# Decoder layer on eight cores: an explicit list of steps, banks and evicting engines

## The chip, the cores and the metric

The kernel runs as one program on the eight cores of one Trainium2 chip. Each core does its own part and the cores exchange nothing. A time is the device time in microseconds of the slowest core. One profiled execution gives the rows shown here; the other times are unprofiled executions.

## The reference

One decoder layer over `x` (4, 512, 512), with a context of (4, 512, 256). Three blocks follow each other, and each ends in a layer norm of `x + block(x)`:

```
attn:  16 heads of 32, causal softmax(q k^T / sqrt(32)) v, then @ w_o
xattn: query, key = ctx @ Wq^T + bq, ctx @ Wk^T + bk
       a = softmax(query key^T);  x_m = x @ a^T
ffn:   gate, up = bitlinear(x, w_gate), bitlinear(x, w_up)
       y = fwht(silu(gate) * up);  out = bitlinear(y, w_down)
bitlinear: rows scaled by 128 / absmax, rounded, clipped to [-128, 127];
       weights divided by their mean |w|, rounded, clipped to -1, 0, 1
fwht:  Walsh-Hadamard transform over the 2048 values of a row, / sqrt(2048)
```

## The kernel before

Two cores share one batch entry. Each core owns 256 of its 512 rows, as two tiles of 128, called slots `s` = 0 and 1. Slot 0 sees 256 keys and slot 1 sees 512. The 16 heads are handled in four groups `g` of four heads `j`.

All work of TensorE, VectorE and ScalarE comes from one list that `layer_steps` writes (line 129). An entry is a name with its indices, a PSUM bank or none, and a part number. Each of the three engines walks through the whole list and does, for each entry, what its own program has under that name. So the list fixes the order on each engine, and also the order in which a bank is used: a bank has one semaphore that TensorE raises when it is filled (`full`) and one that the evicting engine raises (`emptied`), and `Order.after` turns a name into the count to wait for. TensorE waits until the bank's previous content is emptied before it fills it again.

The names, in the order of the computation:

- `x_split`, `wv_split`, `w_split`, `wx_split`, `ctx_split`: operands are split in a high and a low part, for products of three terms (`three_terms`, lines 776 to 778). `k`, `q` (by group), `v` (by tile of rows), `xproj`, `energy`: such products. `k_out`, `q_out`: ScalarE writes the high part, VectorE the low part.
- `ms(g, s, j)`: the scores of four heads go to the banks of `QUAD` = W0, W1, M0, M1; TensorE does all four at the entry of head 0 (lines 842, 845). VectorE takes each head's negated maximum (616), ScalarE its exponentials and their sum (485).
- `pt(g, s, n)`: transposes of the exponentials (855). Slot 0 has two of them for each group and VectorE copies them out (629); slot 1 has four and ScalarE copies them out (502).
- `sums_inv` (622), `od(g, s)`: probabilities times v, with the inverse sums spread by four more matmuls (865, 869); ScalarE copies the inverses out (494) and VectorE multiplies (`o`, 640).
- `e_norm` (612), `aT` (827, 505): the cross attention, normalized and transposed.
- `abs(k, q)`: ScalarE sums |w| of a quarter of weight k (gate, up, down; 461). `total`, `scale`, `tern(k, q)`: VectorE rounds a quarter to -1, 0, 1 in two instructions (657, 658).
- `wo` (881), `add` (666), `x1T` (886, 509), `xm` (891), `xadd` (677 to 683), `x_quant` (690 to 696), `x2qT` (897), `x_factors`, `factor`: projection, residual, cross attention, residual, rounding, for each slot.
- `gate`, `up` (910), `scaled` (713), `silu` (526), `inner` (725), `h1` (917, 531), `t2` (922, 536), `h2` (927, 540): each for a slot and one of four pieces of 512 columns. `h1`, `t2`, `h2` are the transform in two Hadamard products with a transpose between them; ScalarE copies all three out, the last into `y2` in SBUF.
- `y_max` (729) takes a piece's largest magnitude from `y2`. `y_quant` (736 to 755) is a chain of VectorE: five small instructions, then for each piece a scaling into int16 (746) and a cast to bf16 (753), then two small ones. `yT` (934, 544), `down(s, half)` (942), `out` (761, 763), `out_norm` (769).

The list before is written group by group, mostly with banks taken in turn from rings of two. Slot 0 goes ahead of slot 1, up to the gate products of slot 0 ahead of `xm` of slot 1.

SyncE issues all loads (lines 366 to 402). It loads w_o once `k` and `q` of the last group are filled (393, 394), and the four quarters of w_down in two pairs, after all `tern` of gate and after all `tern` of up, as they use the same memory (398 to 402). GpSimd does three low parts of the v weights and the small powers of the layer norms.

Of the kernel before, what the change touches and what calls it, by code (L numbers as in the profile page):

```python
# [125 lines left out]
QUAD = (W0, W1, M0, M1)  # L126


def layer_steps():
# [33 lines left out]
    for c in range(KD):  # L163
        do(("x_split", c), ("wv_split", c), ("w_split", c))
        if c < KD // 2:
            do(*[it[c:c + 1] for it in v + kq])
        else:
            do(*[it[c:c + 1] for it in kq])
            if c == KD - 1:
                do(("wx_split",), ("k_out", 0), ("q_out", 0), ("ctx_split",))  # L170
            do(*[it[c:c + 1] for it in v])


    turns[s_ring] = turns[o_ring] = 1
    do(item("k", 1, bank=W0), item("q", 1, bank=W1), item("xproj", 0, ring=s_ring), ("k_out", 1), item("xproj", 1, ring=s_ring), ("q_out", 1))
    do(ms(0, 0), ("abs", 0, 0), item("energy", 0, ring=s_ring), one("k", 2), item("energy", 1, ring=s_ring), ("e_norm", 0), ("sums_inv", 0, 0))
    do(one("q", 2), ("k_out", 2), ("e_norm", 1), item("energy", 2, ring=s_ring), ("q_out", 2), item("energy", 3, ring=s_ring))
    do(ms(0, 1), pt(0, 0, 0), pt(0, 0, 1), ("e_norm", 2), ("e_norm", 3), ("abs", 0, 1), one("k", 3), one("q", 3), ("k_out", 3), ("q_out", 3))
    do(("sums_inv", 0, 1), one("od", 0, 0), ms(1, 0), ("o", 0, 0), pt(0, 1, 0), pt(0, 1, 1), ("abs", 0, 2), pt(0, 1, 2), pt(0, 1, 3), ("sums_inv", 1, 0), ms(2, 0))
    do(one("od", 0, 1), pt(1, 0, 0), pt(1, 0, 1), ("abs", 0, 3), ("o", 0, 1), one("aT", 0), ("sums_inv", 2, 0), ms(3, 0), one("od", 1, 0), pt(2, 0, 0), pt(2, 0, 1), ("o", 1, 0))  # L180
    do(one("total", 0), ("scale", 0), ("sums_inv", 3, 0), one("od", 2, 0), ms(1, 1), pt(3, 0, 0), pt(3, 0, 1), ("o", 2, 0), ("abs", 1, 0), ("tern", 0, 0), one("od", 3, 0))
    do(one("aT", 1), ("sums_inv", 1, 1), ("o", 3, 0), ("tern", 0, 1), one("aT", 2), one("aT", 3))
    do(pt(1, 1, 0), pt(1, 1, 1), ms(2, 1), ("abs", 1, 1), pt(1, 1, 2), pt(1, 1, 3), ("tern", 0, 2), one("wo", 0, parts=NG))
    do(one("od", 1, 1), ("add", 0), ("sums_inv", 2, 1), ("o", 1, 1), pt(2, 1, 0), pt(2, 1, 1), ms(3, 1), ("abs", 1, 2), ("tern", 0, 3), one("x1T", 0), pt(2, 1, 2), pt(2, 1, 3))
    do(one("od", 2, 1), one("xm", 0), ("o", 2, 1), ("abs", 1, 3), ("xadd", 0), ("sums_inv", 3, 1), one("total", 1), ("scale", 1), ("tern", 1, 0), pt(3, 1, 0), pt(3, 1, 1), pt(3, 1, 2), pt(3, 1, 3))
    do(("x_quant", 0), ("tern", 1, 1), one("od", 3, 1), item("x2qT", 0, ring=s_ring), ("silu_table",), ("x_factors", 0), ("o", 3, 1), ("tern", 1, 2), one("wo", 1, parts=NG), ("abs", 2, 0), ("tern", 1, 3), ("add", 1))
    do(item("factor", 0, ring=s_ring), one("x1T", 1), ("abs", 2, 1))


    def h1(s, n):  # L190
        return item("h1", s, n, ring=s_ring)

    def t2(s, n):
        return item("t2", s, n, bank=O0 if s == 0 else (O0, M0)[n % 2])

    def h2(s, n):
        return item("h2", s, n, bank=O1 if s == 0 else (O1, M1)[n % 2])

    def yT(s, n):
        return item("yT", s, n, ring=s_ring)  # L200

    turns[wide] = turns[m_ring] = 1
    g, up = ({(s, n): it for s in range(SLOTS) for n in range(NS) for it in [item(kind, s, n, ring=ring)]}
             for kind, ring in (("gate", wide), ("up", m_ring)))
    do(g[0, 0], ("scaled", 0, 0), g[0, 1], ("silu", 0, 0), ("abs", 2, 2), up[0, 0])
    do(("scaled", 0, 1), ("silu", 0, 1), one("xm", 1), ("inner", 0, 0), ("abs", 2, 3), up[0, 1], h1(0, 0), ("xadd", 1), g[0, 2], up[0, 2])
# [800 lines left out]
```

## Time and profile before

| | us |
|---|---|
| median of 3 executions | 187.83 |
| lowest, highest | 186.92, 187.85 |
| the profiled execution, device time | 186.6 |
| its slowest core, first to last instruction | 184.8 |
| spans of the eight cores | 181.1 to 184.8 |

| engine | busy us | share of the span | instructions |
|---|---|---|---|
| TensorE, matmuls | 145.2 | 79% | 1254 |
| TensorE, weight loads | 116.0 | 63% | 1254 |
| VectorE | 112.3 | 61% | 234 |
| ScalarE | 101.4 | 55% | 201 |
| GpSimd | 7.6 | 4% | 17 |

The profile's page cuts the span into 40 slices of 4.6 us, with busy shares and the granted TensorE clock in tenths:

```profile
PE   7958999698796765599592697394998999969980
DVE  1345451626943464796519008998397678997982
ACT  4265562474857594577739434263666346745330
PEclk9999999799699997869969569969999999996999
```

A digit is the share of the slice in which an engine was busy; 9 stands for 90% or more. A matmul's busy time includes its pipeline, so a full row doesn't mean that the array is at its peak.

### The profile page before, as it was taken

What the parts mean: (1) busy time and instruction counts of PE and PEld (TensorE: products, weight loads), DVE (VectorE), ACT (ScalarE), POOL (GpSimd) and SP (SyncE); (2) the same over time, 40 slices, a digit from 0 to 9 for tenths busy, and PEclk for the clock granted to TensorE, in tenths of its full rate; (3) what the DMA queues carried; (4) which work ended last, traced back from release to release, by engine and by line L of the source; (5) the groups of instructions that cost most, each with busy time, mean ns of one, the idle gap of its engine ahead of it and who ended that gap; (6) DMA issues with size and microseconds to landing.
All of it is one profiled execution on the core that took longest, in us unless ns stands there. A gap on an engine that the chain in (4) does not pass through costs nothing.

```text
span 184.8 us, 3325 instructions; the slowest of 8 cores (181.1 to 184.8 us)
## 1 busy us (share of the span) xinstructions
PE 145.2 (79%) x1254; PEld 116.0 (63%) x1254; DVE 112.3 (61%) x234; ACT 101.4 (55%) x201; POOL 7.6 (4%) x17
## 2 busy tenths in 40 slices
PE   7958999698796765599592697394998999969980
PEld 7746887485584654376271536144598999859770
DVE  1345451626943464796519008998397678997982
ACT  4265562474857594577739434263666346745330
POOL 0024100000000000000000002000010000000011
PEclk9999999799699997869969569969999999996999
DMA  5899899997006300000000750001900000000003
...
DMA packets 5054, 20.58 MB, mean 111 GB/s; under 512 B 816, under 2 KB 1072, under 8 KB 3376
## 3 DMA queue, kind: packets, MB, share of 16 engines
...
q14 instruction: 4, 0.03, 0.0%
...
## 4 chain that ended last, share of the span: by engine, by line
PE 49%; DVE 23%; ACT 12%; issue 6%; DMA 5%; SPq 2%; POOLq 0%; POOL 0%; ACTq 0%; DVEq 0%
PE bank L910 6%; DMA w_raw<-w_qk 5%; PE bank L891 5%; PE bank L776 4%; PE bank L777 4%; PE bank L778 4%; DVE rounded L657 4%; PE bank L865 4%; PE bank L942 4%; ACT exps L485 3%; PE bank L842 3%; ACT absolute L461 3%; PE bank L855 3%; PE bank L927 3%; PE bank L917 3%
## 5 line engine op out<-in xcount | busy, mean ns | idle before, releaser
L485 ACT ACTIVATE exps<-bank,neg_max 128x256 f32<-128x256 f32 (+1 forms) x32 | 18.1, 580 | 11.3 <-DVE neg_max L616 8.8
L616 DVE TENSOR_REDUCE neg_max<-bank 128x1 f32<-128x256 f32 (+1 forms) x32 | 15.6, 550 | 11.7 <-PE bank L845 11.7
L865 PE MATMUL bank<-probsT,v_sb 128*32 128x128 f32 x192 | 8.6, 323 | 13.9 <-ACT probsT L502 9.3
L855 PE MATMUL bank<-ident,exps 128*128 128x128 f32 x96 | 14.4, 296 | 4.0 <-ACT e_sb L476 2.0
L865 PEld LDWEIGHTS bank<-probsT,v_sb 128*32 128x32 f32 x192 | 6.0, 126 | 16.1 <-issue 13.7
L855 PEld LDWEIGHTS bank<-ident,exps 128*128 128x128 f32 x96 | 11.5, 150 | 6.0 <-ACT probsT L502 2.5
L776 PE MATMUL bank<-xT_lo,wqkv_hi 128*128 128x512 f32 (+1 forms) x32 | 11.9, 370 | 1.2 <-DVE wqkv_lo L559 1.2
L502 ACT COPY probsT<-bank 128x512 f32<-128x512 f32 x16 | 8.8, 602 | 5.1 <-PE bank L855 5.1
L777 PE MATMUL bank<-xT_hi,wqkv_lo 128*128 128x512 f32 (+1 forms) x32 | 11.4, 356 | 0.0
L778 PE MATMUL bank<-xT_hi,wqkv_hi 128*128 128x512 f32 (+1 forms) x32 | 11.2, 351 | 0.0
L559 DVE TENSOR_TENSOR wqkv_lo<-w_raw,wqkv_hi 128x1024 fp32r<-128x1024 f32 (+1 forms) x5 | 5.6, 1120 | 7.9 <-ACT wqkv_hi L445 7.8
L927 PE MATMUL bank<-hadamards,y1T 128*128 128x128 f32 x64 | 9.8, 309 | 0.4 <-ACT y1T L536 0.4
L927 PEld LDWEIGHTS bank<-hadamards,y1T 128*128 128x128 f32 x64 | 8.8, 216 | 0.7 <-ACT y L540 0.6
L461 ACT ACTIVATE absolute<-down_raw 128x2048 bf16<-128x2048 f32 x4 | 7.6, 1907 | 2.8 <-DMA down_raw<-down 2.8
L891 PE MATMUL bank<-aT,x1T 128*128 128x512 f32 x16 | 9.1, 725 | 0.0
L881 PE MATMUL bank<-wo_raw,oT 128*128 128x512 f32 x16 | 8.9, 712 | 0.0
L917 PE MATMUL bank<-hadamards,inner 128*128 128x128 f32 x64 | 8.7, 279 | 0.0
L526 ACT ACTIVATE gated<-scaled 128x512 f32<-128x512 f32 x8 | 5.0, 626 | 6.4 <-DVE scaled L713 6.4
L910 PE MATMUL bank<-x2qT,up_t 128*128 128x128 bf16 x128 | 8.5, 219 | 0.0
L776 PEld LDWEIGHTS bank<-xT_lo,wqkv_hi 128*128 128x128 f32 x32 | 6.6, 206 | 2.8 <-DVE wqkv_lo L559 1.8
L910 PE MATMUL bank<-x2qT,gate_t 128*128 128x128 bf16 x128 | 8.3, 219 | 0.0
L910 PEld LDWEIGHTS bank<-x2qT,up_t 128*128 128x128 bf16 x128 | 7.7, 98 | 0.6 <-issue 0.6
(152 smaller groups left out, 338.2 us busy)
## 6 DMA issues: line engine op xcount, KB each, us to landing
gate_raw<-gate SPq DMA_DIRECT2D x4, 1024.0 KB, 18.0
up_raw<-up SPq DMA_DIRECT2D x4, 1024.0 KB, 19.7
down_raw<-down SPq DMA_DIRECT2D x4, 1024.0 KB, 7.6
...
wo_raw<-w_o SPq DMA_DIRECT2D x1, 1024.0 KB, 6.3
...
```

Source lines behind the costliest of these rows:

```text
L461: act.activation(absolute[min(k, 1)][:], raw[k][q], ACT.Abs, accum_out=abs_sum[:, k, q:q + 1]).then_inc(summed, 1)
L485: act.activation(exps[s][:, j, :], src[:, 0:Q if s == 0 else T], ACT.Exp, bias=neg_max[:, g, s, j:j + 1], accum_out=sums_of[:, g, s, j:j + ...
L616: dve.tensor_reduce(neg_max[:, g, s, j:j + 1], src[:, 0:Q if s == 0 else T], AX_X, ALU.max, negate=True).then_inc(max_ready, 1)
L776: pe.matmul(out, lhs[0], rhs[1], start=start, stop=False)
L777: pe.matmul(out, lhs[1], rhs[0], start=False, stop=False)
L778: return pe.matmul(out, lhs[0], rhs[0], start=False, stop=stop)
L855: ins = pe.transpose(out[:, at:at + P], exps[s][:, j, pos * P:(pos + 1) * P], ident[:])
L865: pe.matmul(out[DH * j:DH * (j + 1), 0:P], v_sb[:, pos, head * DH:(head + 1) * DH], probsT[s][:, j, pos * P:(pos + 1) * P], start=pos == 0 ...
L891: ins = pe.matmul(out[:, :], x1T[:, c, s * P:(s + 1) * P], aT[:, c, :], start=c == 0, stop=c == TT - 1)
L910: ins = pe.matmul(out[:, j * P:(j + 1) * P], weight[:, c, (4 * n + j) * P:(4 * n + j + 1) * P], x2qT[:, s, c * P:(c + 1) * P], start=c == ...
L917: ins = pe.matmul(out[:, j * P:(j + 1) * P], inner[:, n, j * P:(j + 1) * P], h128, start=True, stop=True)
L927: ins = pe.matmul(out[:, j * P:(j + 1) * P], y1T[:, n % 2, j * P:(j + 1) * P], h16, start=True, stop=True)
```

## The change

The list is rewritten entry by entry with a bank for each entry, from the last chunk of the k, q, v products on; the rings and the helper functions of the phases are gone. Steps of both slots are interleaved: slot 1 goes ahead of slot 0 in each group's attention, `q` of group 2 comes first and `k`, `q` of group 3 later, all `tern` of up stand ahead of `x_quant 0`, both `xm` ahead of the first gate product. Which engine copies a `pt` out is a set: 15 on VectorE and 9 on ScalarE (before 8 and 16). VectorE takes the maxima of two heads in one instruction over two neighbouring banks, at the entry of the odd head, and ScalarE's exponentials of either wait for it. The transformed row stays in PSUM: `y_max` reads the bank, `y_scale` makes the factor, ScalarE rounds from the bank into int16 (`y_round`, which empties the bank), and VectorE clips and casts (`y_cast`). The int16 rows have a buffer for each slot. SyncE waits for every `v`, `k` and `q` before it loads w_o. Both halves of `down` wait for the copied `yT`.

The core of the diff; of the list's 53 new lines a part is shown, and the remaining ones have the same form:

```diff
+DVE_TURNS = {(0, 0, 0), (0, 0, 1), (0, 1, 0), (0, 1, 1), (0, 1, 2), (0, 1, 3), (1, 1, 1), (1, 1, 2), (1, 1, 3), (2, 0, 0), (2, 0, 1), (2, 1, 0), (2, 1, 1), (2, 1, 2), (2, 1, 3)}
...
+    do(v[3][3:4], v[1][3:4], v[0][3:4], at(O0, "q", 2), ("q_out", 2), v[2][3:4], at(M1, "ms", 0, 1, 3))
+    do(at(M0, "ms", 0, 1, 2), at(W1, "ms", 0, 1, 1), at(W0, "ms", 0, 1, 0), ("sums_inv", 0, 1), at(S0, "xproj", 0))
+    do(at(S1, "xproj", 1), at(M1, "k", 1), ("k_out", 1), at(W1, "q", 1), ("q_out", 1), ("abs", 0, 0))
+    do(at(S1, "energy", 0), at(O0, "energy", 1), at(M0, "ms", 0, 0, 2), at(W0, "ms", 0, 0, 0), at(M1, "ms", 0, 0, 3))
+    do(at(W1, "ms", 0, 0, 1), at(S0, "energy", 2), at(S1, "energy", 3), ("abs", 0, 1), at(O0, "pt", 0, 1, 1))
+    do(at(M0, "pt", 0, 1, 2), at(O1, "pt", 0, 1, 3), at(O0, "pt", 0, 1, 0), at(W1, "ms", 1, 1, 1))
...
+    do(at(O0, "od", 1, 0), at(S1, "pt", 2, 1, 0), ("abs", 1, 2), at(S0, "pt", 2, 0, 1), at(M1, "ms", 3, 1, 3))
+    do(at(W1, "ms", 3, 1, 1), at(M0, "ms", 3, 1, 2), at(W0, "ms", 3, 1, 0), at(S1, "pt", 2, 0, 0), ("o", 1, 0))
+    do(("tern", 0, 1), at(S0, "od", 2, 1), ("tern", 0, 2), at(O1, "wo", 0, parts=4)[0:1], at(O0, "od", 2, 0))
...
+    do(at(S0, "total", 1), ("scale", 1), ("sums_inv", 3, 0), at(O1, "wo", 0, parts=4)[2:3], at(W0, "aT", 3))
+    do(at(M0, "pt", 3, 0, 1), ("tern", 1, 0), ("tern", 1, 1), at(O0, "pt", 3, 0, 0), at(S0, "od", 3, 1), ("o", 3, 1))
+    do(at(O0, "od", 3, 0), ("o", 3, 0), ("tern", 1, 2), at(S1, "wo", 1, parts=4)[2:3], ("add", 0), ("tern", 1, 3))
+    do(at(M1, "aT", 1), ("silu_table",), ("add", 1), at(M0, "aT", 2), at(O1, "wo", 0, parts=4)[3:4], at(W1, "aT", 0))
+    do(at(O1, "x1T", 0), at(S1, "wo", 1, parts=4)[3:4], at(M1, "xm", 0), at(M0, "x1T", 1), ("abs", 2, 0), ("xadd", 0))
+    do(("x_quant", 0), ("x_factors", 0), ("abs", 2, 1), at(O0, "xm", 1), at(S1, "x2qT", 0), ("xadd", 1), ("abs", 2, 2))
+    do(("scaled", 0, 0), at(M0, "factor", 0), ("abs", 2, 3), ("silu", 0, 0), at(S0, "gate", 0, 0), ("x_quant", 1))
...
+    do(("y_max", 0, 3), at(O1, "h2", 0, 0), at(O0, "t2", 0, 2), at(W0, "h1", 1, 2), at(M0, "h1", 1, 3), ("y_scale", 0))
+    do(("y_max", 1, 0), ("y_max", 1, 1), at(S0, "h2", 0, 1), at(O0, "t2", 0, 3), at(M0, "h2", 0, 2))
...
+    do(at(O1, "down", 0, 1, parts=4)[3:4], at(O0, "yT", 1, 1), at(W1, "yT", 1, 2), at(M0, "yT", 1, 3))
+    do(at(W0, "down", 1, 1, parts=4)[0:1], at(M1, "down", 1, 0, parts=4)[0:3], ("out_norm", 0))
+    do(at(M1, "down", 1, 0, parts=4)[3:4], ("out", 1, 0), ("out", 1, 1), ("out_norm", 1))
+    do(at(W0, "down", 1, 1, parts=4)[1:4])
...
-            wait_full(sp, ("k", NG - 1))
-            wait_full(sp, ("q", NG - 1))
+            for t in range(TT):
+                wait_full(sp, ("v", t))
+            for g in range(NG):
+                wait_full(sp, ("k", g))
+                wait_full(sp, ("q", g))
...
-                    act.wait_ge(max_ready, maxes.after(name))
+                    act.wait_ge(max_ready, maxes.after((*name[:3], j // 2 * 2 + 1)))
...
-                if kind == "h2":
-                    s, n = name[1:]
-                    wait_full(act, name)
-                    act.copy(y2[:, s, n * 512:(n + 1) * 512], src[:, :]).then_inc(emptied[bank], 1)
+                if kind == "y_round":
...
+                    act.wait_ge(y_scale_ready, s + 1)
+                    act.activation(y2_steps[s][:, n * 512:(n + 1) * 512], ps[at][:, :], ACT.Copy,
+                                   scale=row[:, s, 7:8]).then_inc(emptied[at], 1)
...
-                    dve.tensor_reduce(neg_max[:, g, s, j:j + 1], src[:, 0:Q if s == 0 else T], AX_X, ALU.max,
-                                      negate=True).then_inc(max_ready, 1)
+                    dve.tensor_reduce(neg_max[:, g, s, j - 1:j + 1], every_bank[:, QUAD[j - 1]:QUAD[j] + 1, 0:Q if s == 0 else T],
+                                      AX_X, ALU.max, negate=True).then_inc(max_ready, 1)
...
-                    wait_emptied(dve, ("h2", s, n))
-                    dve.tensor_reduce(y_abs[:, s, n:n + 1], y2[:, s, n * 512:(n + 1) * 512], AX_X, ALU.max,
+                    wait_full(dve, ("h2", s, n))
+                    dve.tensor_reduce(y_abs[:, s, n:n + 1], ps[bank_of[("h2", s, n)]][:, :], AX_X, ALU.max,
...
+                if kind == "y_cast":
...
+                    dve.tensor_scalar(y2q[:, s, cols], y2_steps[s][:, cols], QB - 1.0, None, ALU.min).then_inc(y2q_ready, 1)
```

## Rows read from the trace of the kernel before

**Rows 1.** Cores: span and mean granted TensorE clock of the slowest.

```profile
core 4: 184.8 us, clock 0.916
```

**Rows 2.** Windows: length, busy PE, PEld, DVE, ACT, POOL; PEclk, DMA share, GB/s.

```profile
34.06:127.64 93.58, 68.50 (x598) 48.42 (x599) 55.53 (x118) 55.57 (x127) 0.97 (x2) 0.85 0.24 84
127.64:179.68 52.04, 48.45 (x530) 44.16 (x527) 40.77 (x94) 29.12 (x49) 1.54 (x4) 0.97 0.11 42
179.68:184.80 5.12, 0.00 (x0) 0.00 (x0) 1.66 (x4) 0.00 (x0) 0.74 (x2) 0.97 0.27 102
...
139.20:155.50 16.30, 16.29 (x218) 16.21 (x219) 12.54 (x25) 8.58 (x16) 0.00 (x0) 1.00 0.01 2
```

**Rows 3.** The chain that ended last, by engine.

```profile
PE 49%; DVE 23%; ACT 12%; issue 6%; DMA 5%; SPq 2%; POOLq 0%; POOL 0%; ACTq 0%; DVEq 0%
```

**Rows 4.** The same chain in order of time: start, length, engine and line.

```profile
52.65 0.23 PE bank L778
...
62.32 1.08 PE bank L865 x32
...
68.51 1.04 PE bank L855 x8
...
105.83 5.44 PE bank L891 x8
...
130.49 3.50 PE bank L891 x8
...
142.40 0.89 PE bank L910 x16
...
151.40 0.45 PE bank L922 x4
...
153.63 0.99 PE bank L927 x8
...
171.01 3.49 PE bank L942 x32
```

**Rows 5.** Timeline, TensorE: start, length, engine, line; from one `ms` to the next step.

```profile
83.65 0.51 PE L842 MATMUL bank<-qk_lo,qk_hi 32*128 32x512 f32 x4
...
85.00 1.04 PE L855 MATMUL bank<-ident,exps 128*128 128x128 f32 x8
```

**Rows 6.** Timeline around one long stall and of the chain on VectorE.

```profile
99.86 1.92 ACT L461 ACTIVATE absolute<-up_raw 128x2048 bf16<-128x2048 f32 x1
...
102.22 1.10 ACT L502 COPY probsT<-bank 128x512 f32<-128x512 f32 x2
103.47 1.94 PE L865 MATMUL bank<-probsT,v_sb 128*32 128x128 f32 x32 [5.40 <-ACT probsT L502]
...
118.52 1.28 DVE L657 TENSOR_SCALAR rounded<-up_raw,w_scale 128x2048 int16<-128x2048 f32 x1
...
126.34 0.69 DVE L666 TENSOR_TENSOR x_own<-bank,x_own 128x512 f32<-128x512 f32 x1
```

**Rows 7.** Groups by form: busy us, mean ns of one, idle before, releaser.

```profile
L485 ACT ACTIVATE exps<-bank,neg_max 128x512 f32<-128x512 f32 x16 | 10.8, 687 | 5.2 <-DVE neg_max L616 5.2
L616 DVE TENSOR_REDUCE neg_max<-bank 128x1 f32<-128x512 f32 x16 | 9.9, 683 | 7.0 <-PE bank L845 7.0
...
L616 DVE TENSOR_REDUCE neg_max<-bank 128x1 f32<-128x256 f32 x16 | 5.7, 418 | 4.7 <-PE bank L845 4.7
...
L729 DVE TENSOR_REDUCE y_abs<-y 128x1 f32<-128x512 f32 x8 | 5.2, 682 | 1.3 <-ACT y L540 1.0
L629 DVE COPY probsT<-bank 128x512 f32<-128x512 f32 x8 | 5.1, 684 | 2.3 <-PE bank L855 2.3
...
L540 ACT COPY y<-bank 128x512 f32<-128x512 f32 x8 | 4.7, 584 | 4.7 <-PE bank L927 4.7
...
L746 DVE TENSOR_SCALAR y_steps<-y,row 128x512 int16<-128x512 f32 x8 | 3.7, 482 | 0.1
```

**Rows 8.** DMA issues: KB each, median us from issue to landing.

```profile
down_raw<-down SPq DMA_DIRECT2D x4, 1024.0 KB, 7.6
...
wo_raw<-w_o SPq DMA_DIRECT2D x1, 1024.0 KB, 6.3
```

More of the change, by code:

```diff
@@ L145, in do, with at @@
             work.extend(w if isinstance(w, list) else [(w, None, 0, 1)])
+    def at(bank, *name, parts=1):
+        return item(*name, bank=bank, parts=parts)
     def ms(g, s):
@@ L170, in layer_steps @@
                 do(("wx_split",), ("k_out", 0), ("q_out", 0), ("ctx_split",))
[L171 to L206, printed above, removed]
@@ L210, in layer_steps @@
-    do(g[1, 3], ("scaled", 1, 3), h2(0, 1), up[1, 3], t2(0, 2), ("silu", 1, 3), h1(1, 2), ("inner", 1, 3), ("tern", 2, 2), ("tern", 2, 3), ("y_max", 0, 1), h2(0, 2), t2(0, 3), h1(1, 3), ("y_max", 0, 2))
-    down = [[item("down", s, 0, bank=(W0, M0)[s], parts=NS), item("down", s, 1, bank=(W1, M1)[s])] for s in range(SLOTS)]
-    do(h2(0, 3), t2(1, 0), t2(1, 1), ("y_max", 0, 3), ("y_quant", 0), h2(1, 0), h2(1, 1), t2(1, 2), t2(1, 3), yT(0, 0), yT(0, 1))
-    do(("y_max", 1, 0), ("y_max", 1, 1), h2(1, 2), h2(1, 3), yT(0, 2), yT(0, 3), ("y_max", 1, 2), ("y_max", 1, 3))
@@ new lines, in layer_steps @@
+    do(("y_round", 0, 0), at(W1, "h2", 1, 1), ("y_round", 0, 2), ("y_round", 0, 1), at(S1, "t2", 1, 3))
+    do(at(M0, "h2", 1, 2), ("y_cast", 0, 0), ("y_cast", 0, 1), ("y_round", 0, 3), at(W0, "yT", 0, 0), ("y_cast", 0, 2))
+    do(at(O1, "yT", 0, 1), at(S0, "h2", 1, 3), at(W0, "yT", 0, 2), at(O0, "yT", 0, 3), ("y_max", 1, 2))
+    do(("y_cast", 0, 3), ("y_max", 1, 3), ("y_scale", 1), at(S1, "down", 0, 0, parts=4)[0:2], ("y_round", 1, 0))
+    do(("y_round", 1, 1), ("y_cast", 1, 0), ("y_cast", 1, 1), at(O1, "down", 0, 1, parts=4)[0:1])
@@ L316, in decoder_layer @@
     psum = ExitStack()
-    ps = [psum.enter_context(nc.psum_tensor(f"bank{k}", [P, 512], F32)) for k in range(8)]
+    every_bank = psum.enter_context(nc.psum_tensor("banks", [P, 8, 512], F32))
+    ps = [every_bank[:, k, :] for k in range(8)]
     sem = nc.alloc_semaphore
@@ L494, in _ @@
                     act.copy(o_inv[:, s * P:(s + 1) * P], src[:, P:2 * P]).then_inc(inv_copied, 1)
-                if kind == "pt" and name[2] == 1:
-                    g, s, j = name[1:]
+                if kind == "pt" and name[1:] not in DVE_TURNS:
+                    g, s, n = name[1:]
                     wait_full(act, name)
@@ L938, in _ @@
                     wait_ternary(pe, 2, range(4))
-                    if half == 0:
-                        wait_emptied(pe, *[("yT", s, n) for n in range(part * NS // parts, (part + 1) * NS // parts)])
+                    wait_emptied(pe, *[("yT", s, n) for n in range(part * NS // parts, (part + 1) * NS // parts)])
                     for n in range(part * FT // parts, (part + 1) * FT // parts):
```

70 lines of the change are left out of this document (44 added, 26 removed).

## Prediction, made before the changed kernel was built or timed

> **What bounds the kernel now.** I read the cores first: the slowest spans 184.8 us at a mean clock of 0.916, so TensorE stood at its lower level for a good part [rows 1]. Then the windows by stage. From the first scores at 34.06 to the first gate product at 127.64, TensorE was busy for 68.5 of 93.6 us at a clock of 0.85; no other engine reached 60% there. From there to the last `down` it was busy for 48.5 of 52.0, at 0.97, and the last 5.12 are the tail behind it [rows 2]. So the first of these stages holds the loss, 25.1 us of idle TensorE, and no engine is full: it is the order. The chain is about half TensorE, then VectorE, ScalarE and 6% "issue", which is waiting that nothing explains, some 11 us [rows 3]. The timeline shows the pattern: at 99.86 ScalarE takes up an `abs` of 1.92 us that nobody needs, the copies of two `pt` start only at 102.22, and TensorE, next in its list at `od`, stood 5.40 us. From 118.52 on the second kind: three `tern` of up follow `x_quant 0` on VectorE, and `add 1` comes only at 126.34 [rows 6].
>
> **What TensorE has to do.** The change leaves its products alone, so I add them up at the pitches of the chain at full clock, three per product of 512 columns at 0.23 each [rows 4]:
> - a `k` is 12 of these, 2.76; a `q` half of it, 1.4; an `energy` 0.69
> - an `ms` of slot 1 is 1.35, the distance of two starts [rows 5]; of slot 0, with half the columns, I estimate 1.0
> - two `pt` 1.04 less their overlap, so 0.47 each; an `aT`, `x1T` or `t2` 0.45; an `od` of slot 1 is 1.08 and about 0.2 for the sums, 1.3; of slot 0 0.8 (estimate)
> - an `xm` 3.50; a part of `wo` is two such instructions of eight, 0.9; a `gate` or `up` 0.89; an `h1` or `h2` 0.97; a `down` 3.49 / 2 [rows 4]; a `yT` 0.24 (estimate: four half-width transposes).
>
> From 34.06 to 127.64 stand 2 k, 2 q, 4 energy, 8 ms, 24 pt, 8 od, 4 aT, 8 parts of wo, 2 x1T, 1 xm and 0.5 of small ones: 5.5 + 2.8 + 2.8 + 9.4 + 11.3 + 8.4 + 1.8 + 7.2 + 0.9 + 3.5 + 0.5 = 54.1. It was busy for 68.5, so the low clock and unfilled pipelines took 14.4, or 0.57 for each idle us. The stage behind: 16 x 0.89 + 16 x 0.97 + 8 x 0.45 + 8 x 0.24 + 7.0 = 42.3, with 0.5 of small ones 42.8, and before also the second `xm`.
>
> **The new order, walked through.** I follow the new list entry by entry, each step at its pitch, late only where its input or its bank is.
> Up to 20 us nothing changes: loads end that stage. Then `q 2` and `ms(0, 1)` are put ahead of `xproj`, so TensorE reaches the end of `q 1` at 34.9 with 2.8 us more done than before at 34.06. Left until the first gate product: 54.1 + 3.5 (the second `xm` now comes first) - 2.8 = 54.8.
> Some times of the walk, so that it can be followed: the four exponentials of `ms(0,1)` end at 31.8, while TensorE does `xproj` and `k 1`; `ms(0,0)` starts at 36.3; `pt(0,1,1)` at 38.8, after `energy 1` is out of O0; `ms(1,1)` at 41.5; `k 2` 43.4, `k 3` 49.5, `q 3` 54.6 to 56.0; `ms(2,1)` 53.2, `ms(3,1)` 65.1, `ms(3,0)` 72.4; `wo 0` starts at 68.2 and, a part at a time between the others, ends at 84.7; `xm 0` 87.9 to 91.4, `xm 1` 92.5 to 96.0. On VectorE the maxima of `ms(1,1)` run 42.9 to 45.4 and those of `ms(3,1)` 66.8 to 69.2; `x_quant 0` ends at 95.8.
> Waits of TensorE over 0.2 us in the walk: `pt(0,1,0)` for O0, copied by VectorE, 0.6; `pt(2,1,1)` for `o(0,0)`, 0.5; `pt(2,1,2)` for `o(1,1)`, 0.4; `od(2,0)` for the copy of `pt(2,0,0)`, which on VectorE stands behind the two paired maxima of `ms(3,1)`, 1.1; `pt(3,1,0)` for its bank 0.5; `wo 0` for `o(3,0)` 0.3; `x1T 0` for `add 0`, behind `tern(1,2)` of 2.0 on VectorE, 1.3; the second `xm` for ScalarE's copy 0.6; gate for the copy of `x2qT` 0.7; ten smaller together 1.8. That is 7.8. Gate starts at 34.9 + 54.8 + 7.8 = 97.5 in place of 127.64.
> From there to the last `down` the walk finds 0.7 of waits, mainly `h2(1,2)` for a bank that `y_round` empties: 97.5 + 42.8 + 0.7 = 141.0. The tail is the same code: 5.1, so 146.1.
>
> **What a walk leaves out.** The lower clock: 7.8 + 0.7 idle us at 0.57 give 4.9. Hand-overs: of the 11 us of issue in the chain I keep 3, as the new chain lies mostly on TensorE (bounds 0 and 11). Sum 154.0. The profiled execution took 186.6 against a span of 184.8, so 1.8 outside: 155.8; and it lies 1.2 below the median of the runs shown, 187.83. So **157**.
>
> **The edits one by one.**
> - Maxima in pairs: 418 ns at 256 columns and 683 at 512 give 1.04 ns a column, so a pair of slot 1 takes 1.21 and of slot 0 0.68 [rows 7]. VectorE saves 16 x 0.15 = 2.4. The first exponential of a pair waits 0.53 or 0.27 longer; an exponential takes 0.69 and hides the next one. It is in the walk.
> - `pt` on 15 to 9: VectorE gets 7 x 0.68 = 4.8, ScalarE loses 7 x 0.58. Over the stage both stay under 85% in the walk; the price is the 1.1 us above.
> - The row in PSUM: `y_quant`'s eight scalings of 0.48 leave VectorE (3.9); ScalarE's eight copies turn into eight `y_round`. This form is not in the trace: between 0.58 (a copy) and 0.69 (with an operand for each row) [rows 7]; I take 0.62. It now lies between the factor and `yT`: the first one ready costs 0.6 in place of 0.48. Eight banks are held for the factor, which costs `h2(1,2)` 0.3 and hardly more, since `down` waits for the same factor; with the cover gone it were two `h2`, 2 us. The max from PSUM is bounded by 683 (PSUM) and 682 (SBUF), so nothing. The Trainium skill, page "VectorE: DVE Perf Modes", section "The TRN2 errata", says that a VectorE instruction pays 120 cycles of 0.96 GHz with a PSUM source and 58 with one in SBUF; by this estimate `y_max` would lose 8 x 0.065 = 0.5 us, which the two maxima of 682 and 683 ns don't show.
> - SyncE's queue: w_o goes out once `q 3` is filled, in the walk at 56.0, and lands 6.3 later [rows 8]; its first use is at 68.2, so 5.9 of slack, and `x_own` behind it is needed later still. `down`'s pairs follow `tern(0,3)` at 78.2 and `tern(1,3)` at 88.5; with 7.6 a transfer, two at a time 10, the last is there by 98.5, and its `abs` stands at 99.2. GpSimd's powers keep their order and their cover, two VectorE instructions.
> - The longer wait lists cost no time where all is long done. TensorE's queue behind `down` part 0 of the second half holds only `down` and `yT`.
>
> **Rivals.**
> 1. *The walk holds, with its surcharge*: 157, own range 149 to 163. For it: from 139.2 to 155.5 the old list already kept TensorE busy for 16.29 of 16.30 at a clock of 1.00, where steps of both slots are interleaved [rows 2]. Chance 0.64.
> 2. *Late items on queues in order*: twelve `abs` of 1.93 still stand in ScalarE's list between copies. If half of them meet a copy that TensorE waits for, as at 99.86, 6 x 1.93 = 11.6: 169, and with the clock (0.57 each) up to 175. I write 170. For it: the 5.40 above. Against it: more entries stand between an `abs` and the next use. Chance 0.22.
> 3. *The walk without any surcharge*: 146.1 + 3.0 = 149. Chance 0.05.
> 4. *Nothing is gained*: the pieces on VectorE depend on each other in any order: 188. Against it: `tern` of up needs only its total. Chance 0.03.
> 5. *Slower, by the clock*: if TensorE stays at 1.2 GHz from 34.9 on, its steps stretch as `xm` did, 5.44 against 3.50 [rows 4], by 0.55 of 97.6 = 53.7; with 152 for the rest 206. It decides from two thirds of that work at the lower level. The stretch with a clock of 1.00 came with TensorE full, and the new order fills it. Chance 0.04. The Trainium skill, page "TensorE: Matmul & The Clock Gate", says in "What's actually happening" that the throttled clock is the default and activity releases it; by that, a fuller TensorE goes against this rival.
>
> The remaining 0.02 lies below 148. Faster by over 0.5% (about what a measurement of this kernel can tell from no change) is 1, 2, 3 and the rest, 0.93; the same 0.03; slower 0.04. The range 149 to 173 holds nearly all of 1, half of 3 and two thirds of 2.
>
> **What would show it.** VectorE's instructions 234 - 16 + 7 - 8 = 217 and ScalarE's 201 - 7 = 194. First gate product at 97 to 105; TensorE idle before it, from 34.9, under 14 us in place of 25; mean clock over 0.95; paired maxima 1.21 and 0.68; `y_round` 0.58 to 0.69; w_o landed before the first `wo`; last `down` to the end 5.1. The forecast is wrong where the gate starts after 112, where the clock stays under 0.92, or where waits of TensorE for copies behind an `abs` exceed 5 us.

## The result, and the profile after

| | before | after |
|---|---|---|
| median of 4 executions, us | 187.54 | 148.88 |
| lowest, highest | 186.92, 187.85 | 148.18, 149.78 |
| ratio, 95% interval | | 0.794 (0.788 to 0.801) |
| profiled execution, device time | 186.6 | 148.2 |
| its slowest core, first to last instruction | 184.8 | 146.4 |
| spans of the eight cores | 181.1 to 184.8 | 144.9 to 146.4 |

The change takes 20.5% off. The forecast was 157, so 8 us too long, and the median lies 0.1 below the lower end of the range, 149. Executions in which one die (four of the eight cores) ran for a stretch at a lower clock than the other are left out of the times below, 10 of 11 and 5 of 6 of them in two kernels of experiments 1 and 3; where that leaves a kernel with one or two, its number stands with that count.

The kernel's page after: span, engines and the rows that answer to the page of before.

```profile
span 146.4 us, 3328 instructions; the slowest of 8 cores (144.9 to 146.4 us)
...
PE 130.4 (89%) x1254; PEld 106.0 (72%) x1254; DVE 112.8 (77%) x217; ACT 97.4 (67%) x194; POOL 7.5 (5%) x17
...
PE   7898299999979899999899969889999999989940
...
DVE  0345386466889888998999999899979989986761
...
PEclk9999999999999999999999999999999999999995
...
PE 52%; DVE 23%; DMA 8%; issue 6%; ACT 5%; SPq 2%; POOL 1%; POOLq 0%; DVEq 0%; ACTq 0%
```

VectorE does the same amount of work as before (112.8 against 112.3 us) and TensorE the same instructions, at 130.4 us of busy time against 145.2. Behind the fifth slice the row of PE has no digit under 6 until the tail, and the clock stays in its top tenth. The windows of the slowest core, with the columns of [rows 2], cut at the end of `q 1`, at the first gate product and at the last `down`:

```profile
35.83:97.90 62.07, 57.26 (x580) 39.44 (x579) 56.11 (x109) 50.94 (x115) 0.97 (x2) 1.00 0.49 152
97.90:140.80 42.90, 42.38 (x522) 41.03 (x520) 36.69 (x83) 26.91 (x47) 1.53 (x4) 1.00 0.01 4
140.80:146.40 5.60, 0.02 (x1) 0.00 (x0) 2.08 (x5) 0.00 (x0) 0.74 (x2) 0.72 0.25 94
```

Against [rows 2]: the gate starts at 97.90 in place of 127.64, so what lies ahead of it gave 29.7; the stage behind takes 42.90 in place of 52.04, so 9.1, of which 3.5 is the second `xm` that now stands ahead of the gate; the tail is 0.5 longer. Together that is the whole difference between the two spans, 38.4. TensorE stood idle for 4.8 us in the attention stage (62.07 - 57.26), where it had been 25.1. Its granted clock is 1.00, where it had been 0.85. A clock of 1.00 is the upper level, 2.4 GHz, and 0.50 the lower one, 1.2 GHz; a mean between them is mostly that of a stretch that has both.

TensorE's timeline after: start, length, line, and in brackets the idle time before and what ended it. These are the idle times over 0.4 us between 38 us and the end.

```profile
41.73 0.66 PE L876 MATMUL banks<-ident,exps 128*128 128x128 f32 x4 [0.41 <-DVE probsT L658]
...
49.11 0.39 PE L863 MATMUL banks<-qk_lo,qk_hi 32*128 32x256 f32 x4 [0.45 <-ACT exps L509]
...
71.04 0.65 PE L886 MATMUL banks<-probsT,v_sb 128*32 128x128 f32 x16 [0.59 <-DVE oT L668]
...
87.06 0.63 PE L907 MATMUL banks<-ident,x_own 128*128 128x128 f32 x4 [1.11 <-DVE x_own L694]
93.24 3.67 PE L912 MATMUL banks<-aT,x1T 128*128 128x512 f32 x8 [0.72 <-issue]
...
97.62 0.46 PE L923 MATMUL banks<-factor_diag,ones 128*128 128x128 f32 x2 [0.45 <-DVE factor_diag L732]
97.91 1.06 PE L931 MATMUL banks<-x2qT,gate_t 128*128 128x128 bf16 x16
...
129.84 1.16 PE L948 MATMUL banks<-hadamards,y1T 128*128 128x128 f32 x8 [0.52 <-ACT y_steps L566]
```

The longest is 1.11, `x1T 0` behind `tern(1, 2)` and `add 0` on VectorE. Before, the longest was 5.40 [rows 6]. No wait for a copy behind an `abs` is among them. The groups by form (busy, mean ns of one, idle before):

```profile
L509 ACT ACTIVATE exps<-banks,neg_max 128x512 f32<-128x512 f32 x16 | 10.8, 686 | 3.9 <-DVE neg_max L645 3.9
...
L658 DVE COPY probsT<-banks 128x512 f32<-128x512 f32 x15 | 9.6, 680 | 0.4 <-PE banks L876 0.4
L645 DVE TENSOR_REDUCE neg_max<-banks 128x2 f32<-128x1024 f32 x8 | 9.4, 1220 | 3.1 <-PE banks L866 3.1
...
L645 DVE TENSOR_REDUCE neg_max<-banks 128x2 f32<-128x512 f32 x8 | 5.3, 682 | 0.8 <-PE banks L866 0.8
L757 DVE TENSOR_REDUCE y_abs<-banks 128x1 f32<-128x512 f32 x8 | 5.3, 688 | 1.0 <-PE banks L948 0.8
...
L566 ACT ACTIVATE y_steps<-banks,row 128x512 int16<-128x512 f32 x8 | 5.0, 697 | 0.3 <-DVE row L767 0.3
```

The DMA issue of w_o, with the columns of [rows 8]:

```profile
wo_raw<-w_o SPq DMA_DIRECT2D x1, 1024.0 KB, 7.3
```

### The profile page after: what moved, and what is told of

The parts are those of the page before. It is cut to its first block, busy times and chain, and to the rows that moved or that the text cites. A ratio compares the mean times of both kernels' runs of the same rounds, so it can differ in the third digit from the quotient of the medians.

```text
span 146.4 us, 3328 instructions; the slowest of 8 cores (144.9 to 146.4 us)
## 1 busy us (share of the span) xinstructions
PE 130.4 (89%) x1254; PEld 106.0 (72%) x1254; DVE 112.8 (77%) x217; ACT 97.4 (67%) x194; POOL 7.5 (5%) x17
## 4 chain that ended last, share of the span: by engine, by line
PE 52%; DVE 23%; DMA 8%; issue 6%; ACT 5%; SPq 2%; POOL 1%; POOLq 0%; DVEq 0%; ACTq 0%
PE banks L931 10%; DMA w_raw<-w_qk 8%; PE banks L797 5%; PE banks L798 5%; PE banks L799 5%; DVE rounded L685 5%; PE banks L938 5%; PE banks L948 5%; PE banks L863 3%; PE banks L876 3%; DVE neg_max L645 3%; ACT y_steps L566 2%; PE banks L912 2%; PE banks L866 2%; PE banks L943 2%
## 5 line engine op out<-in xcount | busy, mean ns | idle before, releaser
L509 ACT ACTIVATE exps<-banks,neg_max 128x512 f32<-128x512 f32 (+1 forms) x32 | 18.4, 585 | 4.9 <-DVE neg_max L645 4.9
L645 DVE TENSOR_REDUCE neg_max<-banks 128x2 f32<-128x1024 f32 (+1 forms) x16 | 14.7, 951 | 3.9 <-PE banks L866 3.9
L876 PE MATMUL banks<-ident,exps 128*128 128x128 f32 x96 | 13.5, 277 | 1.0 <-DVE probsT L658 0.4
L797 PE MATMUL banks<-xT_lo,wqkv_hi 128*128 128x512 f32 (+1 forms) x32 | 11.2, 350 | 3.1 <-DVE wqkv_lo L586 3.1
L876 PEld LDWEIGHTS banks<-ident,exps 128*128 128x128 f32 x96 | 10.8, 141 | 3.4 <-ACT exps L509 0.9
L799 PE MATMUL banks<-xT_hi,wqkv_hi 128*128 128x512 f32 (+1 forms) x32 | 10.8, 337 | 0.0
L798 PE MATMUL banks<-xT_hi,wqkv_lo 128*128 128x512 f32 (+1 forms) x32 | 10.8, 336 | 0.0
L658 DVE COPY probsT<-banks 128x512 f32<-128x512 f32 x15 | 9.6, 680 | 0.4 <-PE banks L876 0.4
L948 PE MATMUL banks<-hadamards,y1T 128*128 128x128 f32 x64 | 8.7, 278 | 0.5 <-ACT y_steps L566 0.5
L902 PE MATMUL banks<-wo_raw,oT 128*128 128x512 f32 x16 | 8.4, 616 | 0.1
```

The costliest lines, as they stand in the source:

```text
L509: act.activation(exps[s][:, j, :], src[:, 0:Q if s == 0 else T], ACT.Exp, bias=neg_max[:, g, s, j:j + 1], accum_out=sums_of[:, g, s, j:j + ...
L645: dve.tensor_reduce(neg_max[:, g, s, j - 1:j + 1], every_bank[:, QUAD[j - 1]:QUAD[j] + 1, 0:Q if s == 0 else T], AX_X, ALU.max, negate=Tru ...
L658: dve.tensor_copy(probs_columns(s, n), src[:, :]).then_inc(emptied[bank], 1)
L797: pe.matmul(out, lhs[0], rhs[1], start=start, stop=False)
L798: pe.matmul(out, lhs[1], rhs[0], start=False, stop=False)
L799: return pe.matmul(out, lhs[0], rhs[0], start=False, stop=stop)
```

## The experiments

The forecast failed by its surcharges, so two questions stood: which part of the change brings what, and what an idle us of TensorE costs beyond itself. Each edit is against the kernel after, unless it says otherwise. A label says what was built.

**1. The two halves apart.** The first kernel keeps the new list as far as `xadd 0` and goes on with the old one, with the row copied to SBUF as before.

```diff
-    do(("x_quant", 0), ("x_factors", 0), ("abs", 2, 1), at(O0, "xm", 1), at(S1, "x2qT", 0), ("xadd", 1), ("abs", 2, 2))
...
+    do(("x_quant", 0), item("x2qT", 0, ring=s_ring), ("x_factors", 0), item("factor", 0, ring=s_ring), ("abs", 2, 1))
...
+    do(g[0, 0], ("scaled", 0, 0), g[0, 1], ("silu", 0, 0), ("abs", 2, 2), up[0, 0])
...
+                if kind == "h2":
...
+                    act.copy(y2[:, s, n * 512:(n + 1) * 512], src[:, :]).then_inc(emptied[bank], 1)
```

> The list of the changed kernel up to the first residual after cross attention, the old list behind it, with the row copied to SBUF as before; paired maxima and the new split of the pt copies stay. Theory (the order of each stage brings that stage's gain by itself): the first gate product starts at 97 to 99, the old stage behind it then takes its 52.0 and the tail 5.1, so a span of 154 to 157 and a time near 157. Rival (the second stage was slow only because it started with TensorE at the lower clock and behind late loads): the stage shrinks with the first, to 47 or less, and the time is 152 or less.

Measured: 163.07 (162.56 to 163.42), ratio 0.871 (0.868 to 0.874). Gate starts at 98.49, as it should; from there to the last `down` it takes 57.3 (8.51 + 48.80), and neither the 52.0 of the theory nor the 47 of its rival. Its timeline and windows:

```profile
97.10 0.58 PE L919 MATMUL banks<-ident_b,x2q 128*128 128x128 bf16 x4 [4.27 <-DVE x2q L725]
```

```profile
35.80:98.49 62.69, 54.42 (x574) 38.63 (x574) 56.62 (x109) 48.76 (x112) 0.97 (x2) 0.98 0.50 156
98.49:107.00 8.51, 8.51 (x67) 6.50 (x66) 2.40 (x4) 7.11 (x9) 0.00 (x0) 0.78 0.02 5
107.00:155.80 48.80, 46.94 (x466) 44.14 (x463) 38.57 (x87) 22.36 (x40) 1.54 (x4) 0.82 0.00 1
```

With the second `xm` put back behind the gate, TensorE has nothing to do during `x_quant 0` and stands 4.27 us. Right behind the wait the clock is at its lower level (0.50 from 97 to 102), then back at 0.97, and for the last 49 us it is 0.82 here and 0.81 in the seven other cores. In the kernel after the same products run at 1.00. This gave a new theory: one long wait costs far more than its length.

The second kernel keeps the old list up to `x1T 1` and puts the new one behind it.

```diff
-    do(v[3][3:4], v[1][3:4], v[0][3:4], at(O0, "q", 2), ("q_out", 2), v[2][3:4], at(M1, "ms", 0, 1, 3))
...
+    do(item("k", 1, bank=W0), item("q", 1, bank=W1), item("xproj", 0, ring=s_ring), ("k_out", 1), item("xproj", 1, ring=s_ring), ("q_out", 1))
...
+    do(at(O0, "xm", 1), ("xadd", 1), ("abs", 2, 2))
```

> The old list up to the transpose of the second residual, the new one behind it with the row kept in PSUM; paired maxima stay, and so does the set of pt copies on VectorE. Theory: the first stage keeps its 93.6 or so, the second xm of 3.5 now stands ahead of the gate, then 42.9 and the tail 5.6: the second stage gains 6 to 9 against before, so 178 to 182. Rival (the gain of the second stage depends on what the first left ready, its sums of w_down above all, which the old order loads late): 184 to 187.

Measured: 182.02, one execution, against 187.34 of the kernel before, so 5 us faster. The four cores of the profiled execution's second die span 174.5 to 177.3. Core 4 of them, TensorE:

```profile
119.56 0.63 PE L895 MATMUL banks<-ident,x_own 128*128 128x128 f32 x4 [2.94 <-DVE x_own L682]
120.91 5.31 PE L900 MATMUL banks<-aT,x1T 128*128 128x512 f32 x8 [0.72 <-ACT x1T L521]
126.06 1.06 PE L919 MATMUL banks<-x2qT,gate_t 128*128 128x128 bf16 x16
```

Its gate starts at 126.06, only 1.6 earlier than before, although the second `xm` (5.31, with the clock low behind a wait) now stands ahead of it. The gain is behind the gate, as forecast for this kernel.

The first half alone is worth 24. The second is worth 5 alone and 14 on top of the first. About 4.5 of these 14 is the clock: with the wait of 4.27 filled (experiment 5), the first half alone is worth 29, and the second adds some 10 to it. Together they give 38.7.

**2. The row in PSUM.** ScalarE copies `h2` to SBUF, VectorE scales and casts, as in the kernel before; the list is kept.

```diff
-                if kind == "y_round":
...
+                if kind == "h2":
...
+                    wait_full(act, name)
+                    act.copy(y2[:, s, n * 512:(n + 1) * 512], src[:, :]).then_inc(emptied[bank], 1)
```

> The changed kernel, but ScalarE copies the transformed row to SBUF as before, and VectorE takes the maxima there and does both steps of the rounding. Order theory: VectorE gets eight instructions of 0.48 back, those of slot 1 in the chain to the last down; 1 to 3 us slower than the changed kernel, 150 to 152. Rival (the row in PSUM is what made the last stage shorter): 5 us or more slower, 154 or above.

Measured: 151.29 (150.52 to 152.22), ratio 0.809 (0.805 to 0.813), so 2.4 slower than after, within the 1 to 3 that were expected. Its timeline shows where: `yT` waits five times for `y2q`, at first for 1.16, then for 0.28 to 0.49.

```profile
132.00 0.38 PE L953 MATMUL banks<-ident_b,y2q 128*128 128x128 bf16 x4 [1.16 <-DVE y2q L774]
```

The row in PSUM is worth these 2.4 us, a sixteenth of the gain.

**3. Details of the list.** One maximum for each head, two instructions where the pair had one:

```diff
-                    dve.tensor_reduce(neg_max[:, g, s, j - 1:j + 1], every_bank[:, QUAD[j - 1]:QUAD[j] + 1, 0:Q if s == 0 else T],
-                                      AX_X, ALU.max, negate=True).then_inc(max_ready, 1)
+                    for i in (j - 1, j):
+                        wait_full(dve, ("ms", g, s, i))
+                        dve.tensor_reduce(neg_max[:, g, s, i:i + 1], every_bank[:, QUAD[i], 0:Q if s == 0 else T],
+                                          AX_X, ALU.max, negate=True).then_inc(max_ready, 1)
```

> The changed kernel with one maximum for each head again, 32 of them; nothing else. VectorE gets 16 x 0.15 = 2.4 us back and is busy for 56.1 of the 62.1 us before the gate. Theory (VectorE is next to the bound there): 1 to 2.4 slower, 150 to 151.3. Rival (what counts is when the first exponential of a pair may start, 0.53 earlier here): no change or up to 1 faster, 148 to 149.

Measured: 147.43 (147.39 to 149.08), ratio 0.789 (0.780 to 0.797). Its groups by form:

```profile
L509 ACT ACTIVATE exps<-banks,neg_max 128x512 f32<-128x512 f32 x16 | 10.8, 686 | 3.2 <-DVE neg_max L645 3.2
L645 DVE TENSOR_REDUCE neg_max<-banks 128x1 f32<-128x512 f32 x16 | 9.9, 684 | 2.4 <-PE banks L866 2.4
...
L645 DVE TENSOR_REDUCE neg_max<-banks 128x1 f32<-128x256 f32 x16 | 5.8, 414 | 0.3 <-PE banks L866 0.3
```

VectorE is 1.0 busier here (9.9 + 5.8 against 9.4 + 5.3), and ScalarE's exponentials of 512 columns wait for maxima for 3.2 us in place of 3.9. The interval overlaps that of after: pairing the maxima brought nothing, and may have cost a us. That misses the theory, which had it 1 to 2.4 slower.

The old split of the `pt` copies, 8 on VectorE and 16 on ScalarE, in the new list:

```diff
-DVE_TURNS = {(0, 0, 0), (0, 0, 1), (0, 1, 0), (0, 1, 1), (0, 1, 2), (0, 1, 3), (1, 1, 1), (1, 1, 2), (1, 1, 3), (2, 0, 0), (2, 0, 1), (2, 1, 0), (2, 1, 1), (2, 1, 2), (2, 1, 3)}
+DVE_TURNS = {(g, 0, n) for g in range(4) for n in range(2)}
```

> The changed kernel with the old split of the pt copies: slot 0 on VectorE, slot 1 on ScalarE, list as it is. VectorE gives up 7 x 0.68 = 4.8, ScalarE takes up 7 x 0.6 = 4.2 in a stage where it is busy for 50.9 of 62.1, its copies now behind abs of 1.93 in its list. Theory (late items on a queue in order): 2 to 5 slower, 151 to 154. Rival (VectorE is the bound, ScalarE has room): 1 to 3 faster, 146 to 148.

Measured: 161.72, one execution; 12.8 slower than after, where 2 to 5 was expected. Its timeline on ScalarE and TensorE:

```profile
42.41 1.95 ACT L485 ACTIVATE absolute<-gate_raw 128x2048 bf16<-128x2048 f32 x1
...
44.30 1.59 ACT L526 COPY probsT<-banks 128x512 f32<-128x512 f32 x3
44.98 1.12 PE L876 MATMUL banks<-ident,exps 128*128 128x128 f32 x4 [3.91 <-ACT probsT L526]
...
93.19 1.08 PE L886 MATMUL banks<-probsT,v_sb 128*32 128x128 f32 x16 [3.86 <-DVE probsT L658]
```

Three copies stand behind an `abs` on ScalarE's queue, and TensorE stands 3.91 us for the first. This is rival 2 of the prediction, the late item on a queue in order: the new list escapes it by the engine that it names for each copy. The clock from 35.8 to 97.9 is 0.90 in this kernel, where it is 1.00 in after: behind the wait of 3.91 and again behind one of 3.86 it is at the lower level for some 6 us each. Then it is back at 1.00 and stays there, though TensorE has hardly a gap for the next 53 us:

```profile
93.19:99.00 5.81, 5.81 (x35) 3.83 (x36) 2.27 (x4) 1.66 (x3) 0.00 (x0) 0.50 0.27 109
99.00:152.00 53.00, 50.78 (x538) 44.29 (x537) 45.92 (x104) 34.30 (x58) 1.77 (x4) 1.00 0.12 41
```

`add` of both slots put ahead of the two last `tern` of up, `xadd 0` and `x_quant 0` ahead of the second `x1T`:

```diff
-    do(at(O0, "od", 3, 0), ("o", 3, 0), ("tern", 1, 2), at(S1, "wo", 1, parts=4)[2:3], ("add", 0), ("tern", 1, 3))
+    do(at(O0, "od", 3, 0), ("o", 3, 0), at(S1, "wo", 1, parts=4)[2:3], ("add", 0), ("tern", 1, 2))
```

> The changed kernel with two quarters of up rounded after the two adds in place of ahead of them, and the statistics of the second row behind the rounding of the first. By the chain of the changed kernel, TensorE waits 1.3 us at x1T 0 for add 0 behind a tern of 2.0, and from there on it runs through to the gate. If that wait sets the end: 0.9 us faster, 148.0. If VectorE, busy for 56.1 of 62.1 us there, is the bound instead, its work is only shifted: no change, 148.9, or up to 1 slower.

Measured: 149.83 (148.45 to 150.67), ratio 0.800 (0.796 to 0.804): no gain. Its timeline:

```profile
86.35 0.63 PE L907 MATMUL banks<-ident,x_own 128*128 128x128 f32 x4 [0.51 <-DVE x_own L694]
...
96.80 0.38 PE L918 MATMUL banks<-ident_b,x2q 128*128 128x128 bf16 x4 [0.60 <-DVE x2q L724]
...
97.93 1.06 PE L931 MATMUL banks<-x2qT,gate_t 128*128 128x128 bf16 x16
```

The wait of `x1T 0` shrank by 0.6, and 0.6 came back at `x2qT`; the gate starts at the same time to 0.1 us. Ahead of it VectorE is the bound: in the kernel after it is busy for 18.5 of the 19.9 us from 78.0 to 97.9. The rival of this forecast, which had VectorE as the bound, held.

**4. What an idle us costs.** VectorE gets five more reductions, 6.24 us together, whose result nobody reads; once all ahead of `add 0`, once spread over five places.

```diff
+            extra = {('add', 0): 5}
...
+                for _ in range(extra.get(name, 0)):
+                    link(dve.tensor_reduce(idle_max[:], v_sb[:, 0:2, :], AX_X, ALU.max))
```

```diff
+            extra = {('pt', 0, 1, 1): 1, ('o', 0, 0): 1, ('pt', 2, 0, 0): 1, ('o', 3, 0): 1, ('add', 0): 1}
```

> The changed kernel with five extra reductions of 1.22 us on VectorE in one place, ahead of add 0, on which TensorE waits for x1T 0; their result is not used. 6.1 us more in the chain. By the surcharge of the forecast (0.57 for each idle us of TensorE, for the clock) it costs 9.6: 158.5. If a wait costs only itself: 6.1, so 155, with the granted clock as before, 0.99.

> The same five reductions, one each ahead of the copy of pt(0,1,1), of o(0,0), of the copy of pt(2,0,0), of o(3,0) and of add 0. By the surcharge as for the single stall, since the idle time is the same in sum: 158. Rival: waits of about 1 us don't lower the clock, and VectorE's 6 us of idle time in the stage take up a part: 152 to 155 and a clock of 0.99.

Measured: in one place 164.75 (executions of 164.34 and 165.16), ratio 0.878 (0.872 to 0.884), so 15.9 slower than after for 6.2 of stall; spread 154.80 and 156.36, so 5.9 to 7.5 slower for the same stall. The timeline and the windows of the kernel with the stall in one place:

```profile
93.08 1.09 PE L911 MATMUL banks<-ident,x_own 128*128 128x128 f32 x4 [7.38 <-DVE x_own L698]
...
95.67 5.30 PE L916 MATMUL banks<-aT,x1T 128*128 128x512 f32 x8
```

```profile
88.00:108.00 20.00, 13.81 (x39) 6.74 (x40) 15.94 (x32) 6.17 (x8) 0.97 (x2) 0.68 0.36 106
108.00:158.00 50.00, 49.76 (x517) 47.70 (x514) 36.41 (x81) 27.03 (x47) 1.53 (x4) 0.81 0.02 7
```

and those of the kernel with the stall spread:

```profile
35.80:104.00 68.20, 58.45 (x576) 40.06 (x574) 61.40 (x111) 50.77 (x114) 0.97 (x2) 0.97 0.40 138
104.00:147.00 43.00, 42.22 (x520) 41.16 (x521) 36.80 (x84) 27.42 (x48) 1.54 (x4) 1.00 0.01 3
```

Spread, TensorE's waits are 2.37 at most and the clock stays at 0.97 and 1.00. In one place the wait is 7.38, and two low clocks follow it. First comes the lower level, 0.50 from 93.1 to 99.1, where the `xm` takes 5.30 in place of 3.67. Then, after two us at 1.00, comes 0.81 for 50 us, on all eight cores, while TensorE is busy for 95% or more of it.

**5. The same wait, filled.** The stall of experiment 4 in one place, with 30 products of ones with ones into a free bank ahead of `x1T 0`; the kernel of experiment 1 with 18 ahead of `x2qT 0`; and the kernel before with 65 in six of its waits.

```diff
+                if name == ("x1T", 0):
+                    wait_emptied(pe, ("aT", 2))
+                    for _ in range(30):
+                        pe.matmul(ps[M0][:, 0:P], ones[:], ones[:], start=True, stop=True)
```

```diff
+                for _ in range({('x2qT', 0): 18}.get(name, 0) if part == 0 else 0):
+                    pe.matmul(out[:, 0:P], ones[:], ones[:], start=True, stop=True)
```

```diff
+FILL = {("od", 2, 0): 7, ("od", 3, 0): 9, ("od", 1, 1): 7, ("od", 2, 1): 20, ("x2qT", 0): 12, ("x1T", 1): 10}
...
+                for _ in range(FILL.get(name, 0) if part == 0 else 0):
+                    pe.matmul(out[:, 0:P], ones[:], ones[:], start=True, stop=True)
```

> The kernel with the single stall of 6.1 us ahead of add 0 (it took 15.9 more than the changed kernel), with 30 matmuls of 128 columns ahead of x1T 0, into a bank that is free; their result is not used. They fill TensorE's wait of 7.4 us. Theory (the other 9.8 us came from the clock, which fell in that wait and then stayed near 0.81 to the end): it stays at 0.98 or more and the time is 155, 6.1 above the changed kernel. Rival (the stall itself shifts other engines' work, the fill changes nothing): 163 to 165, and the stretch behind is as slow.

> The new list for attention with the old one behind it (163.07), with 18 such matmuls ahead of x2qT 0, where TensorE stood for 4.27 us and behind which the granted clock was 0.81 to 0.82. Theory (clock): 0.97 or more behind it and 157, the time expected of that kernel first. Rival (the old list brings the lower clock by itself, by its later waits): 161 or more.

> The kernel before, list as it was, with 65 such matmuls in its six longest waits of TensorE (od 2,0, od 3,0, od 1,1, od 2,1, x2qT 0, x1T 1; 7 to 20 in each). By the forecast the low clock cost 14.4 us of TensorE's time in its first stage, half of its chain being TensorE's: theory 6 to 10 faster, 177 to 181, clock 0.96 or more. Rival (the waits set the time, not the clock): within 2 of 187.5, or slower where a fill outlasts its wait.

Measured: the filled stall 155.32 to 157.25 in three executions, ratio 0.834 (0.828 to 0.841), 8.7 less in the median than without the filling, though VectorE does the same work. Its timeline and windows:

```profile
87.33 6.96 PE L811 MATMUL banks<-ones 128*128 128x128 f32 x60 [0.58 <-ACT aT L530]
...
95.48 3.67 PE L920 MATMUL banks<-aT,x1T 128*128 128x512 f32 x8
```

```profile
88.00:108.00 20.00, 18.83 (x143) 13.73 (x142) 18.66 (x36) 8.79 (x11) 1.78 (x4) 1.00 0.33 113
108.00:147.00 39.00, 38.48 (x464) 37.44 (x462) 32.95 (x76) 23.90 (x44) 0.74 (x2) 1.00 0.01 2
```

`xm` starts at the same time to 0.2 us (95.48 against 95.67), so the filling changed no order; from there on it ran at 1.00. The new attention with the old second half, filled: 157.93 to 159.19 in four executions, ratio 0.845 (0.840 to 0.849), 4.5 less in the median than the 163.07 unfilled. Its windows:

```profile
97.00:156.00 59.00, 49.18 (x535) 44.52 (x534) 44.07 (x101) 29.28 (x50) 2.27 (x6) 0.97 0.05 20
```

The kernel before, filled: 183.38 and 184.43 in two executions, ratio 0.980 (0.973 to 0.986). Its mean clock went from 0.92 to 0.95 and more, in the stage from 34.06 to 127.64 from 0.85 to 0.93, so about half of the low clock was left. The time fell by 4 us, where 6 to 10 was expected and the rival had 2 at most:

```profile
core 6: 182.7 us, clock 0.945
```

**6. A faster version.** The single maxima, and `out_norm 0` moved behind `out(1, 1)` on VectorE, for the 0.5 us by which the tail is longer:

```diff
-    do(at(M1, "down", 1, 0, parts=4)[3:4], ("out", 1, 0), ("out", 1, 1), ("out_norm", 1))
+    do(at(M1, "down", 1, 0, parts=4)[3:4], ("out", 1, 0), ("out", 1, 1), ("out_norm", 0), ("out_norm", 1))
```

> The changed kernel with one maximum for each head (147.43 against 148.88) and the normalization of the first row behind both halves of the second. In the changed kernel out(1,1) starts 0.45 after the last down is done, as VectorE stands behind out_norm 0 and out(1,0). Theory: 0.4 faster than with single maxima alone, 147.0. Rival (both transfers of the output now leave together and the last lands later): 147.5 to 148.5.

Measured: 147.28 to 148.71 in four executions, ratio 0.789 (0.785 to 0.794). That is no better than the single maxima alone (147.0 was expected), and for neither is a gain over the kernel after shown: their intervals overlap.

## Why the prediction missed

**The walk.** Its milestones held within 1.1 us: `q 1` done at 34.9 (35.8), first part of `wo` at 68.2 (69.3), gate at 97.5 (97.9), last `down` ends at 141.0 (140.8), end at 146.1 (146.4). It is right for the sum of the attention stage, 62.6 against 62.07, by luck, as two errors cancel: the waits come to 4.8 us and not 7.8, and TensorE's products to 57.3 and not 54.8. Most of the larger waits that it named are there, some with another cause: `x1T 0` 1.11 (1.3), before `od(2, 0)` 0.59 (1.1, and for the bank that `o(1, 0)` empties, not for a copy), the second `xm` 0.72 (0.6, for nothing that the profile shows, not for a copy), ahead of the gate 0.45 (0.7, for the factor, not for the copy of `x2qT`), `pt(0, 1, 0)` 0.41 (0.6), `h2(1, 2)` 0.52 (0.3).

**The step that failed: the surcharge.** The prediction put 4.9 for the clock and 3 for hand-overs on top of the walk, 7.9 us; the span shows 0.3 of them. That is 7.6 of the 8.1 between forecast and median; the other 0.5 is that the median of after lies 0.7 above its profiled execution, where 1.2 was added. Rival 3, the walk without a surcharge, which had a chance of 0.05, is what happened.
- *The clock.* The prediction took TensorE's extra 14.4 us in the kernel before as a price of 0.57 for each of its idle us, and applied it to 8.5 idle us of another kind. Experiments 4 and 5 show that there is no one price for an idle us. Waits up to 1.1 us cost nothing beyond themselves (clock 1.00 in after). Five of 2.4 or less cost 5.9 to 7.5 for 6.2 of stall. One of 7.38 cost 15.9, of which 8.7 goes once the wait is filled. The length alone doesn't set the price either: the waits of 3.86 in experiment 3 and of 5.40 in the kernel before brought the lower level for some us, as the long ones did, but not the 0.81 to the end (1.00 behind the first, and from 139.2 to 155.5 behind the second [rows 2]). The rate of 0.57 wasn't borne out in the kernel before itself: with about half of its low clock gone it gained 4 us, where half of the 14.4 would be 7, so a part of what TensorE lost there was lost where something else was late anyway. What the other half would bring is open.
- *The hand-overs.* The chain of after has 6% "issue", as much as before [rows 3], yet the walk without them came out right: it used starts and lengths from the chain of before, which may hold them already, so that they were counted twice. That is an argument; no run takes the hand-overs apart, and the 2.5 us by which the products came out longer than in the walk may hold some of them.

**The gain, and where it comes from.** The gate starts 29.7 earlier, as forecast (30.1). It is the order with the choice of engine: with the old split of the copies 12.8 are lost (one execution). The second stage took 42.9 (43.5).

**The edits.** The pairs took 1.22 and 0.68, as forecast, but they save VectorE 1.0 us of busy time and not 2.4, as single ones that follow each other overlap (16 x 0.684 is 10.9, and they are busy for 9.9), and that buys nothing on the path (experiment 3). `y_round` took 697 ns, just above its bound of 0.69. Six of the eight are in the chain that ended last, 3.6 us or 2% of it, and still the stage as a whole came out 0.6 shorter than forecast. The maximum from PSUM took 688 against 682 from SBUF [rows 7]: 0.05 us for eight. The Trainium skill, page "VectorE: DVE Perf Modes", section "The TRN2 errata", gives a PSUM source 120 cycles and one in SBUF 58, 0.5 us for the eight by that estimate; these rows don't show it, and the measurement decides. VectorE has 217 instructions and ScalarE 194, as counted. w_o took 7.3 to land, not 6.3, and made no wait. The tail took 5.6, not 5.1: `out(1, 1)` starts 0.4 after the last `down` because VectorE is still at `out(1, 0)`, which the new list puts behind `out_norm 0`, where the old one had it ahead.

**The rivals.** Rival 2 (late `abs`, 0.22) didn't happen, as the list gives the urgent copies to VectorE; experiment 3 shows it at 3.91 us a case where it doesn't. Rival 4 (nothing, 0.03) is out. Rival 5 (slower by the clock, 0.04) is out: the clock was 1.00 from 35.8 to the last `down`. No kernel stayed at 1.2 GHz; what the experiments show is some us at that level behind a wait and, in two kernels, 0.81 to the end, and these two lost 4.5 and 8.7 us by both together.

**Open.** What brings the 0.81 stays open. It followed waits of 4.27 and 7.38 and went when they were filled, but it didn't follow those of 3.86 and 5.40. Even the 4.27 doesn't always bring it: in one execution of that kernel core 2 had a mean clock of 0.987 and a span of 154.8, the others 0.90 to 0.97 and 157.4 to 161.2 (no trace of it shows that core's waits). Where in the list the wait stands, what follows it, and whether all cores resume at the same time weren't tested apart from its length; the spread stall changes places and lengths together.
